# Turning two Gram matrices in 32 by 32 blocks on VectorE and by way of DRAM, in place of TensorE transposes

### Which function is being tuned?

```python
def _row_stochastic_causal(A, causal_mask):
    A = A * causal_mask
    deg = jnp.maximum(A.sum(axis=-1, keepdims=True), EPS)
    return A / deg
z_l = jnp.einsum('bnd,ed->bne', h, W_lang)
z_g = jnp.einsum('bnd,ed->bne', h, W_grav)
v = jnp.einsum('bnd,ed->bne', h, W_V)
zn = z_l / jnp.maximum(jnp.linalg.norm(z_l, axis=-1, keepdims=True), EPS)
A_l = jnp.maximum(jnp.einsum('bnd,bmd->bnm', zn, zn), 0.0) * not_eye
sq = jnp.sum(z_g * z_g, axis=-1, keepdims=True)
d2 = jnp.maximum(sq + jnp.swapaxes(sq, -1, -2) - 2.0 * jnp.einsum('bnd,bmd->bnm', z_g, z_g), 0.0)
A_g = jnp.exp(-d2 / (2.0 * sigma * sigma)) * not_eye
K = w_l * _row_stochastic_causal(A_l, causal_mask) + (1.0 - w_l) * _row_stochastic_causal(A_g, causal_mask)
out = jnp.einsum('bnd,ed->bne', jnp.einsum('bnm,bmd->bnd', K, v), W_O)
return _layernorm(x + out)
```

### Which lines change?

For all groups but the last, VectorE transposes P (straight from PSUM, in two halves) and Q in 32 by 32 blocks. SyncE stores the 512 KB of blocks to DRAM and, once they have landed, loads them in four transfers to the partitions where they belong. S and D are then added from the returned blocks; the additions now stand after the third split of V on VectorE, the fourth split of V after them. ScalarE no longer copies P out of PSUM. The last group keeps the TensorE transposes. The blocks of x have one buffer in place of two, and their next load starts when the fourth graph of the group before is turned. GpSimd scales S after the layernorm factors, not ahead of them.

The diff, cut to its core:

```diff
-        x_blocks = [sb(f"x_blocks{i}", [P, GB * C, P]) for i in range(2)]
+        x_blocks = sb("x_blocks", [P, GB * C, P])
+        block_turned = sb("block_turned", [P, C, A * GB, Q])
+        whole_turned = sb("whole_turned", [P, C, A * GB, Q])
...
+            def turn_over(g):
+
+                sp.wait_ge(turned_blocks, 3 * (g + 1))
+                sp.dma_start(turn_dram, block_turned[:].rearrange("p j v r -> p j (v r)")).then_inc(turn_stored, 16)
+                sp.wait_ge(turn_stored, 16 * (g + 1))
+                for j in range(C):
+                    sp.dma_start(whole_turned[j * Q:(j + 1) * Q].rearrange("p i v r -> p i (v r)"),
+                                 turn_dram.rearrange("(i r) j k -> j r i k", r=Q)[j]).then_inc(turn_loaded, 16)
...
+                    turn_over(g)
                     scale_to_rows(g)
...
-                    pe.wait_ge(pl_copied, 2 * g)
+                    pe.wait_ge(s_made, g)
...
-                    if b == 0:
-                        turn_p(g, before == 0)
-                    if b == 1:
-                        turn_q(g, before == 0)
+                    if b == 0 and last:
+                        pe.wait_ge(pl_copied, 2)
+                        turn(p_l, turn_ps, turned_p)
+                    if b == 1 and last:
+                        pe.wait_ge(q_made, g + 1)
+                        turn(q_g, turq_ps, turned_q)
...
-            def load_blocks(g, parity, x_group):
-
-                act.wait_ge(xt_turned, GB * (g - 1))
+            def load_blocks(g, x_group):
+
+                act.wait_ge(xt_turned, GB * g)
                 for q in range(P // Q):
-                    act.dma_start(x_blocks[parity][q * Q:(q + 1) * Q],
+                    act.dma_start(x_blocks[q * Q:(q + 1) * Q],
                                   x_group[:, :, q * P:(q + 1) * P].rearrange("b (j p) d -> p (b j) d", p=Q))\
-                        .then_inc(blocks_loaded[parity][q], 16)
+                        .then_inc(blocks_loaded[q], 16)
...
-                copy_pl(g, 0)
-                if before == 2:
-                    centre(g - DEPTH, parity, 2)
-                    centre(g - DEPTH, parity, 3)
-                copy_pl(g, 1)
...
+                split_v(g, parity, 3)
                 exp_g(g)
...
-                    load_blocks(g + 2 * AHEAD, parity, x_next)
+                    load_blocks(g + AHEAD + 1, x_next)
...
+            def by_blocks(m):
+                return m.rearrange("p b (i r) -> p b i r", r=Q)
+
+            def turn_blocks_p(g, half, first):
+
+                graphs = slice(2 * half, 2 * half + 2)
+                if half == 0 and not first:
+                    dve.wait_ge(turn_stored, 16 * g)
+                nc.vector.transpose(block_turned[:, :, graphs].rearrange("p j b r -> p b j r"),
+                                    by_blocks(gram_ps[:, graphs, 0])).then_inc(turned_blocks, 1)
+
             def make_q(g):
-                dve.wait_ge(pl_copied, 2 * (g + 1))
-                nc.vector.tensor_tensor(q_g[:], gram_ps[:, :, 1], over_nodes(diag[:, :, 1]), ALU.subtract)\
+                nc.vector.tensor_tensor(q_g, gram_ps[:, :, 1], over_nodes(diag[:, :, 1]), ALU.subtract)\
                     .then_inc(q_made, 1)
 
+            def turn_blocks_q(g):
+                dve.wait_ge(q_made, g + 1)
+                nc.vector.transpose(block_turned[:, :, GB:].rearrange("p j b r -> p b j r"), by_blocks(q_g))\
+                    .then_inc(turned_blocks, 1)
+
             def add_s(g):
-                dve.wait_ge(turned_p, g + 1)
-                nc.vector.tensor_tensor(s_l[:], turn_ps[:], p_l[:], ALU.add).then_inc(s_made, 1)
+                dve.wait_ge(turn_loaded, 16 * C * (g + 1))
+                nc.vector.tensor_tensor(by_blocks(s_l[:]), by_blocks(gram_ps[:, :, 0]),
+                                        whole_turned[:, :, :GB].rearrange("p i b r -> p b i r"), ALU.add)\
+                    .then_inc(s_made, 1)
 
             def add_d(g, before=True):
-                dve.wait_ge(turned_q, g + 1)
                 if before:
                     dve.wait_ge(edges_t_made, 2 * g)
-                nc.vector.tensor_tensor(d_g[:], turq_ps[:], q_g[:], ALU.add).then_inc(d_made, 1)
+                nc.vector.tensor_tensor(by_blocks(d_g[:]), by_blocks(q_g),
+                                        whole_turned[:, :, GB:].rearrange("p i b r -> p b i r"), ALU.add)\
+                    .then_inc(d_made, 1)
...
                 mask_diagonal(g, 0)
+                turn_blocks_p(g, 0, not before)
                 mask_diagonal(g, 1)
-                if not before:
-                    for b in range(GB):
-                        turn_x(1, 1, b)
+                turn_blocks_p(g, 1, not before)
                 diagonal(g)
                 make_q(g)
+                turn_blocks_q(g)
                 if before == 2:
                     layernorm_start(g - DEPTH)
                 split_v(g, parity, 0)
-                add_s(g)
                 if ahead:
-                    turn_x(g + AHEAD, parity, 0)
+                    turn_x(g + AHEAD, 0)
                 turn_scale(g, not before)
                 split_v(g, parity, 1)
+                if ahead:
+                    turn_x(g + AHEAD, 1)
+                split_v(g, parity, 2)
+                add_s(g)
                 add_d(g, before)
                 mask_l(g)
-                if ahead:
-                    turn_x(g + AHEAD, parity, 1)
-                split_v(g, parity, 2)
+                split_v(g, parity, 3)
                 if before:
                     sum_k(g - 1)
                 edges_g(g)
-                split_v(g, parity, 3)
                 edges_lt(g, before)
                 edges_gt(g)
-                if ahead:
-                    turn_x(g + AHEAD, parity, 2)
                 for t in range(NT):
                     split_t(g + 1, t)
                     if t == 1 and before:
                         split_k(g - 1)
                     if t == 2 and ahead:
-                        turn_x(g + AHEAD, parity, 3)
+                        turn_x(g + AHEAD, 2)
                     if t == 3:
                         coefficients(g)
                         turn_coef(g, not before)
+                    if t == 5 and ahead:
+                        turn_x(g + AHEAD, 3)
...
-                scale_s(g)
                 if before:
                     scale_edges(g - 1)
                 if before == 2:
                     layernorm_factors(g - DEPTH, first=g is DEPTH)
+                scale_s(g)
```

More of the change, by code:

```diff
@@ L145, in attention_layernorm @@
         scale_rows = in_wg[:, GB * N:2 * GB * N].rearrange("p (b n) -> p b n", b=GB)
-        p_l = in_wg[:, 2 * GB * N:3 * GB * N].rearrange("p (b n) -> p b n", b=GB)
+        p_l = xt_whole[0][:]
         q_g = in_wg[:, 3 * GB * N:4 * GB * N].rearrange("p (b n) -> p b n", b=GB)
@@ L150, in attention_layernorm @@
         scale_dram = nc.dram_tensor("scale_dram", (GB, N), F32).ap()
+        turn_dram = nc.dram_tensor("turn_dram", (P, C, A * GB * Q), F32).ap()
         coef_dram = nc.dram_tensor("coef_dram", (A * GB, N), F32).ap()
@@ L189, in attention_layernorm @@
         x_loaded = [[sem(f"x_loaded{i}_{b}") for b in range(GB)] for i in range(2)]
-        blocks_loaded = [[sem(f"blocks_loaded{i}_{q}") for q in range(P // Q)] for i in range(2)]
+        blocks_loaded = [sem(f"blocks_loaded{q}") for q in range(P // Q)]
         y_stored = [sem(f"y_stored{b}") for b in range(GB)]
@@ L199, in attention_layernorm @@
         resid_made = sem("resid_made")
+        turned_blocks, turn_stored, turn_loaded = sem("turned_blocks"), sem("turn_stored"), sem("turn_loaded")
         pl_copied, diag_masked, diag_made, q_made = sem("pl_copied"), sem("diag_masked"), sem("diag_made"), sem("q_made")
@@ L234, in _, with blocks_of @@
         def _(sp):
-            def blocks_of(parity, x_group):
+            def blocks_of(x_group):
                 for q in range(P // Q):
-                    sp.dma_start(x_blocks[parity][q * Q:(q + 1) * Q],
+                    sp.dma_start(x_blocks[q * Q:(q + 1) * Q],
                                  x_group[:, :, q * P:(q + 1) * P].rearrange("b (j p) d -> p (b j) d", p=Q))\
-                        .then_inc(blocks_loaded[parity][q], 16)
+                        .then_inc(blocks_loaded[q], 16)
             for k in range(C):
@@ L244, in _ @@
             sp.dma_start(wg_raw[:], by_rows(w_grav)).then_inc(wg_loaded, 16)
-            blocks_of(0, x[0:GB])
+            blocks_of(x[0:GB])
             sp.dma_start(wo_raw[:], by_rows(w_o)).then_inc(wo_loaded, 16)
@@ L250, in _ @@
             sp.dma_start(scalars[:, 1:2], log_sigma.partition_broadcast(P)).then_inc(sigma_loaded, 16)
-            blocks_of(1, x[GB:2 * GB])
+            sp.wait_ge(xt_turned, GB)
+            blocks_of(x[GB:2 * GB])
             sp.wait_ge(wot_made, C)
@@ L589, in _ @@
                 split_t(0, t)
-            load_blocks(AHEAD, 0, x[AHEAD * GB:(AHEAD + 1) * GB])
```

(50 more changed lines are left out.)

### What does the profiler show before the change?

One profiled execution on the slowest core, in us unless ns is written; L12 is line 12 of the kernel. 1 busy time (PEld: TensorE's weight loads), 2 busy tenths in 40 slices (PEclk: granted clock), 3 DMA queues, 4 the chain that ended last, 5 costly groups with the idle time before them and its releaser, 6 DMA issues.

```text
span 1151.8 us, 20130 instructions
## 1 busy us (share of the span) xinstructions
PE 1123.9 (98%) x5817; PEld 962.3 (84%) x5817; DVE 837.1 (73%) x1691; ACT 552.3 (48%) x1058; POOL 532.0 (46%) x1047
## 2 busy tenths in 40 slices
PE   8999999999999999999999999999999999999992
PEld 7878888888888888888888888888888888888882
DVE  4477777777777778777777777777777777787665
ACT  4342445544444554444555444455454455544434
POOL 1033554454554445455445455444545544454531
PEclk9999999999999999999999999999999999999996
DMA  9342354423455433345443345544334554321334
GB/s 231 64 107 41 65 138 129 124 72 104 122 137 137 128 106 88 89 137 137 132 133 91 83 108 137 137 128 109 102 80 129 137 137 128 99 92 58 101 92 146
DMA packets 118974, 129.90 MB, mean 113 GB/s; under 512 B 10528, under 2 KB 76192, under 8 KB 118944
## 3 DMA queue, kind: packets, MB, share of 16 engines
q1 hardware_dynamic: 55584, 98.06, 29.4%
q10 hardware_dynamic: 63360, 31.46, 13.0%
HBM read 95.75 MB, written 33.74 MB: 112 GB/s over the span
## 4 chain that ended last, share of the span: by engine, by line
PE 94%; DVE 1%; POOL 1%; issue 1%; DMA 1%; ACT 1%; SPq 0%; DVEq 0%; POOLq 0%; ACTq 0%
PE ring L331 46%; PE ring L350 10%; PE ring L352 10%; PE ring L351 10%; PE gram_ps L363 5%; PE gram_ps L365 5%; PE gram_ps L364 5%; PE turq_ps L384 1%; PE turn_ps L384 1%; DMA wg_raw<-in_L_gnn_W_grav 1%; PE gram_ps L331 1%; DVE t_lo L706 0%; PE turn_ps L331 0%; ACT wo_raw L614 0%; POOL wl_raw L1107 0%
## 5 line engine op out<-in xcount | busy, mean ns | idle before, releaser
L1118 POOL TENSOR_TENSOR xt_lo<-xt_whole,xt_hi 128x512 fp32r<-128x512 f32 x128 | 162.1, 1303 | 366.9 <-ACT xt_hi L527 366.9
L331 PE MATMUL ring<-xt_hi,u_hi 128*128 128x512 f32 x640 | 249.0, 389 | 0.0
L331 PE MATMUL ring<-xt_lo,u_hi 128*128 128x512 f32 x640 | 249.0, 389 | 0.0
L331 PE MATMUL ring<-xt_hi,u_lo 128*128 128x512 f32 x640 | 249.0, 389 | 0.0
L527 ACT ACTIVATE t_hi<-ring 128x512 fp32r<-128x512 f32 x256 | 153.1, 598 | 182.9 <-PE ring L331 175.9
L706 DVE TENSOR_TENSOR t_lo<-ring,t_hi 128x512 fp32r<-128x512 f32 x256 | 172.3, 685 | 93.1 <-ACT t_hi L527 91.6
L350 PE MATMUL ring<-wvo_hi,xt_hi 128*128 128x512 f32 x512 | 205.8, 402 | 0.0
L527 ACT ACTIVATE v_hi<-ring 128x512 fp32r<-128x512 f32 x128 | 76.5, 598 | 261.8 <-PE ring L352 260.4
L352 PE MATMUL ring<-wvo_hi,xt_lo 128*128 128x512 f32 x512 | 200.0, 391 | 0.0
L351 PE MATMUL ring<-wvo_lo,xt_hi 128*128 128x512 f32 x512 | 199.5, 390 | 0.0
L363 PE MATMUL gram_ps<-t_hi,xt_hi 128*128 128x256 f32 x512 | 144.9, 283 | 1.5 <-DVE t_lo L706 1.5
(11 more groups left out here) (144 smaller groups left out, 1906.8 us busy)
## 6 DMA issues: line engine op xcount, KB each, us to landing
x_blocks<-in_x ACTq DMA_DIRECT2D x120, 256.0 KB, 7.4
wo_raw<-in_x SPq DMA_DIRECT2D x64, 256.0 KB, 6.7
wv_raw<-in_x SPq DMA_DIRECT2D x64, 256.0 KB, 6.4
out_y<-wo_raw SPq DMA_DIRECT2D x64, 256.0 KB, 5.0
out_y<-wv_raw SPq DMA_DIRECT2D x64, 256.0 KB, 4.9
wl_raw<-coef_dram SPq DMA_DIRECT2D x31, 512.0 KB, 4.3
wg_raw<-scale_dram SPq DMA_DIRECT2D x31, 256.0 KB, 3.1
x_blocks<-in_x SPq DMA_DIRECT2D x8, 256.0 KB, 11.5
```

The costliest lines, as they stand in the source:

```text
L331: last = nc.tensor.matmul(out, lhsT, rhs, start=(n == 0), stop=(n == len(pairs) - 1))
L1118: nc.gpsimd.tensor_tensor(xt_lo[parity][:, :, b], xt_whole[b][:], xt_hi[parity][:, :, b].bitcast(F32), ALU.subtract).then_inc(xt_lo_made, 1)
```

### What were the times without the change?

| | before |
|---|---|
| median of 3 runs | 1152.42 us |
| profiled execution | 1153.62 us, span 1151.8 us |
| TensorE matmul busy | 1123.9 us (98%) |
| VectorE busy | 837.1 us (73%) |
| ScalarE / GpSimd busy | 552.3 us (48%) / 532.0 us (46%) |
| mean granted TensorE clock | 0.99 of full speed |
| share of the chain that ended last | TensorE 94% |
| DMA | 129.90 MB, mean 113 GB/s |

### Did it help?

New time over old: 1.0499, so slower.

The changed kernel takes 1210.56 us (1206.06 to 1212.79, 4 runs) against 1152.73 us before: the ratio is 1.0499, 95% interval 1.0466 to 1.0531. It is slower, and outside the forecast range.

What follows compares the result with a forecast made beforehand. TensorE, busy 98% of the span, was taken to bound the kernel. Per group, 0.89 us gained against a 1.2 us wait loses some 0.3 us, 10 us in all, giving 1164 us, range 1124 to 1200.

Steps and rivals of the forecast that it cites:

- The gain, 27 us for the transposes (0.89 us a group): On TensorE, dropping two sets of four transposes a group, 0.44 us each, saves 27 us over 31 groups.
- The direction, slower because S waits for the trip: At the fifth projection TensorE waits 1.2 us and gains 0.89 us a group; chance of slower 0.58, of faster 0.36.
- the terms named for the trip, 4.3, 3.1 and 0.9 us: A 512 KB transfer lands after 4.3 us, a 256 KB one after 3.1; issuing four 128 KB loads adds about 0.9.
- The trip, about 9 us in every group: Store to DRAM and loads back in series take about 9 us, from about 570.0 to 579.0, when S can be added.
- slightly worse: Loads of x in flight on the same queue add slightly to the loss of some 0.3 us a group; no size given.
- Nine operations in 5.8 us behind the wait: On VectorE, S through the first split of T: nine operations of about 0.62 us, 5.8 us with hand-overs.
- The price of a wait, taken as its length: TensorE's 1.2 us wait less the 0.89 us gained was counted as some 0.3 us lost per group.
- A wait of 1.2 us: TensorE's fifth projection, due at 583.6, waits for the first split of T, done at 584.8.
- The way to the other side, a trip under 7.8 us: A round trip under 7.8 us hides the wait, keeping nearly all 27 us: 1125 us; chance of faster 0.36.

### Why was the prediction wrong in size and right in direction?

The main cause of the slowdown is the place of the store in SyncE's queue. It goes out behind the four 256 KB loads of x's rows, and in half the groups it lands about 2 us late; S, and through VectorE's strict order the first split of T, come later than TensorE can hide. With those four loads issued behind the round trip and the row scales, and nothing else changed, the kernel took 1132.72 us against 1210.56 us for the change as made and 1151.31 us for the kernel before on the same chip. By estimate some 60 of these 78 us belong to the store (all groups at the 33.8 us of one with a short store), and some 20 to the row scales, which then land 1.1 us later, so that GpSimd's second operation no longer holds VectorE up.

- **The gain, 27 us for the transposes (0.89 us a group): right.** The kernel before without them, with sums of the same cost in place of the real ones, took 1122.93 us, 28.4 us less.
- **The direction, slower because S waits for the trip: right, with luck.** With the trip running but S and D added from untravelled blocks, the kernel took 1125.58 us, and TensorE's waits for the split of T fell from 53.3 to 2.3 us. But the terms named for the trip, 4.3, 3.1 and 0.9 us, add up to 8.3 us and not to about 9; with 8.3 the same sum gives a wait of 0.5 us, less than the 0.89 us gained, and so a faster kernel.
- **The trip, about 9 us in every group: right for the long groups only.** From the store's issue to S it was 9.1 us in a group with a long store (4.64 us for the store and 4.48 us for the loads back) and 7.1 us in one with a short store (2.66 and 4.45). The store's 4.3 us had been read from a broadcast load of the same size. The loads of x on the same queue were named as making it "slightly worse"; in fact they are the difference between the two kinds of group, and moving them made all trips short. The Trainium skill says in "DMA: Bandwidth & Descriptors", section "Queues, rings and completion order", that an issuing engine has one ring on each of the DMA engines and that descriptors are taken in ring order; the 2.65 to 3.3 us of a store issued 2.5 us or more behind the loads and the 4.3 to 5.0 us of one close behind them agree with it. Whether it is that order alone, or also the load of x's blocks from ScalarE's queue at the same time, was not separated.
- **Nine operations in 5.8 us behind the wait, from S to the first split of T: the step that failed.** The start of S to the end of that split took 6.8 to 7.5 us (a start-to-start of 6.2 to 6.8 and one split of 0.68). The term left out GpSimd, whose two operations also start once S is there and hold up VectorE's mask and edge operations: 1.53 and 1.76 us in place of 0.68. With those two cut to 8 of 128 columns the kernel took 1160.58 us, so this mis-sized term, with the clock's fall that hangs on it, was some 50 us of the outcome. With GpSimd out of the way the 5.8 us were right: in the run with the loads moved both of its operations came after VectorE's, and the stretch took 5.8 us (5.1 and one split).
- **The price of a wait, taken as its length: too low.** A wait of 1.2 us was forecast; in the 15 groups with a long store it was 2.4 us, and in 12 of these the clock then fell to its lower level, so that they took 37.5 to 38.1 us from store to store, against 36.2 to 36.5 us in the three where it held. Even where the clock holds a wait costs more than its length: with one of 0.5 us a group took 33.8 us, and with none, in the run with the loads moved, 32.98 us. The clock's price is inside a group and not the cause: with eight idle transposes ahead of the wait the clock held, and the kernel took 1215.31 us, for then 27 of 31 stores were long.
- **The way to the other side, a trip under 7.8 us: right, but not by itself.** With the loads moved the trip was 7.1 us and the kernel faster than before. In the change as made, groups with the same 7.1 us still wait 0.4 to 1 us, since the stretch behind S was longer than assumed.

### What carries over to other kernels?

When a TensorE step is replaced by a trip over DRAM, first list what stands ahead of the store in the same queue, and put every transfer that nobody needs soon behind it: here the order of the issues alone decided between 5% slower and 1.6% faster. Then look at what the moved transfers now follow, for they can delay that too. Also add up the in-order engine's work behind the wait, with what a neighbouring engine starts at the same event. A wait on the busiest engine can cost more than its length, so near break-even look at each group, not at the mean.

### What was not expected of the hardware?

- A VectorE operation on two SBUF inputs lasted 1.53 us in place of 0.68 when a GpSimd operation had begun 0.43 us earlier, and 0.68 us when GpSimd came 0.10 us later. The splits of T, which read one input from PSUM, showed no such stretch. The Trainium skill says in "GPSIMD Engine Reference", section "Specifications", that GpSimd shares its SBUF interfaces with VectorE, with contention for instructions with two SBUF inputs; this trace agrees.
- TensorE's granted clock fell to half behind a wait of 2.4 us in 12 of 15 groups and held behind waits of up to 1.65 us; the slow stretch of some 3 us cost a group about 1.3 us.
- Avoiding that fall with idle transposes gained nothing: short and long groups gave way to nearly all long ones, with a mean of about 36 us either way.
- Four 256 KB loads issued 0.6 us behind a 256 KB broadcast load on the same queue made that load land 4.2 us after its issue in the median, in place of 3.1 us: here what was issued later delayed what went out before. Why was not tested.
- A 512 KB store is acknowledged 2.65 us after its issue when no load of x is close ahead of it, faster than the 4.3 us that the 512 KB broadcast load of the kernel before takes.
